# Attention and feed-forward layers on eight cores: the last two weight groups reordered

## The diff under test

In the list of pieces wkv goes ahead of the last two o pieces, and it is loaded without the columns that were stored twice (512 KB in place of 768 KB). VectorE, not GpSimd, makes its low part. TensorE takes the wkv product ahead of `output(G - 2)`, the transposes of k1 inside that output, and the transposes of the feed-forward weight ahead of `output(G - 1)`. Of wq1's low part VectorE makes one half and GpSimd the other, behind the reciprocal root (`power(1)`). The two LoRA factors are loaded into the buffers of the position bias, and two more LoRA products go ahead of the transposes of the rounded x. In layer 3 the matmul that put y into pY is left out: VectorE adds y to pY after the last product, and takes the mean of x3 from that instruction's sum.

```diff
 for _g in range(G):
     PIECES += [(m, _g + 2) for m in "kqv" if _g + 2 < G]
+    PIECES += [("wkv", 0)] if _g == G - 2 else []
     PIECES += [("o", _g)]
-PIECES += [("wkv", 0), ("wq1", 0), ("wo1", 0), ("w1", 0)]
+PIECES += [("wq1", 0), ("wo1", 0), ("w1", 0)]
...
 def lo_on(piece):
 
-    return "pool" if piece[0] in ("wkv", "wq1", "wo1", "w1") else "dve"
+    return "pool" if piece[0] in ("wo1", "w1") else "dve"
...
-        lora_down, lora_up, row_b, wsb = [spare[:, i * D:(i + 1) * D] for i in range(4)]
+        row_b = spare[:, 0:D]
...
+        lora_down, lora_up, wsb = pb[0][:, :], pb[1][:, :], Qsb[:, :]
...
-        kbd = [pair(f"kbd{r}", [P, KVH // 2, P]) for r in range(2)]
-        aT = [pair("aT", [P, GH, P]), kbd[1]]
+        kbd = [[ring[PIECES.index(("wkv", 0)) % N_SPLIT][i][:, r * GC:(r + 1) * GC]
+                .rearrange("p (g k) -> p g k", k=P) for i in range(2)] for r in range(2)]
+        aT = [pair(f"aT{i}", [P, GH, P]) for i in range(2)]
...
         def lo_ready(piece):
+            if piece[0] == "wq1":
+                return wq1_lo, 2
             return place(lo_sem, lo_on, piece)
...
+            wkv_once = wkv.rearrange("p (c j n) -> p c j n", c=DC, j=2)[:, :, :, HALF:KVC // 2]
...
+                       {"wkv": wkv_once, "wq1": wq1, "wo1": wo1, "w1": w1T}[piece[0]])
+                dst = source(piece)
+                if piece[0] == "wkv":
+                    dst = dst.rearrange("p (c j n) -> p c j n", c=DC, j=2)
+                sp.dma_start(dst, src).then_inc(raw_in[i % N_RAW], 16)
...
                 if piece == ("wq1", 0):
-                    sp.wait_ge(w_rounded, 1)
+                    sp.wait_ge(biased, G - 1)
                     sp.dma_start(lora_down, lora_a).then_inc(lora_in, 16)
+                    sp.wait_ge(biased, G)
                     sp.dma_start(lora_up, lora_b).then_inc(lora_in, 16)
                     sp.dma_start(lora_weight[:, :], lora_w).then_inc(loraw_in, 16)
-                    sp.dma_start(row_b, bias1.partition_broadcast(P)).then_inc(bias_in, 16)
+            sp.wait_ge(w_rounded, 1)
+            sp.dma_start(row_b, bias1.partition_broadcast(P)).then_inc(bias_in, 16)
...
             add_mask(0)
             for g in range(1, G):
                 add_mask(g)
-
-            lo(("wkv", 0))
-            lo(("wq1", 0))
-            power(1)
-            pool.wait_ge(rs_done, 2)
-            pool.tensor_scalar(rsq[:, :], rs[1][:, :], 1.0 / QMAX, None, ALU.mult).then_inc(rs_qmax, 1)
 
             pool.wait_ge(block_chain, 4)
             pool.wait_ge(k1_hi, 1)
...
                                        k1[i][:, r, :].bitcast(F32).unsqueeze(1).to_broadcast([P, KVH // 2, P]),
                                        block[:, :].unsqueeze(2).to_broadcast([P, KVH // 2, P]),
                                        ALU.mult).then_inc(kbd_done, 1)
+            power(1)
+            pool.wait_ge(rs_done, 2)
+            pool.tensor_scalar(rsq[:, :], rs[1][:, :], 1.0 / QMAX, None, ALU.mult).then_inc(rs_qmax, 1)
+            pool.wait_ge(*hi_ready(("wq1", 0)))
+            pool.wait_ge(xq_done, 2)
+            for c in (2, 3):
+                cols = slice(c * GC, (c + 1) * GC)
+                ins = pool.tensor_tensor(part(("wq1", 0), 1)[:, cols], source(("wq1", 0))[:, cols],
+                                         part(("wq1", 0), 0)[:, cols].bitcast(F32), ALU.subtract)
+            ins.then_inc(wq1_lo, 1)
             power(2)
...
                 hi(("o", g - 1))
                 evac_q(g + 1)
                 evac_kT(g + 1)
-                hi(("k", g + 2) if g < G - 2 else ("o", G - 2))
+                hi(("k", g + 2) if g < G - 2 else ("wkv", 0))
                 evac_v(g + 1)
                 evac_probs(g)
                 evac_qT(g + 1)
...
                     hi(("q", g + 2))
                     hi(("v", g + 2))
                 else:
-                    hi(("o", G - 1))
+                    hi(("o", G - 2))
             attn_hi(G - 2)
             exps(G - 1)
-            hi(("wkv", 0))
-            evac_probs(G - 1)
-            act.wait_ge(wsb_t, 1)
-            act.wait_ge(w_rounded, 1)
-            copy(wsb, pS[:, :], wsb_out)
-            attn_hi(G - 1)
             act.wait_ge(kv_done, 1)
             copy(k1sb.rearrange("p (r j n) -> p r j n", r=2, j=2),
                  pK[:, 0:P].rearrange("p (r n) -> p r n", r=2).unsqueeze(2).to_broadcast([P, 2, 2, HALF]), k1_out)
             copy(v1[:, :, 0:HD1], pK[:, P:KVN].rearrange("p (g d) -> p g d", g=KVH), v1_out)
+            hi(("o", G - 1))
+            act.wait_ge(k1t_done, 1)
+            copy(k1[0][:, :, :], pQ[:, 0:2 * P].rearrange("p (r n) -> p r n", r=2), k1_hi)
+            evac_probs(G - 1)
+            act.wait_ge(wsb_t, 1)
+            copy(wsb, pS[:, :], wsb_out)
+            attn_hi(G - 1)
             hi(("wq1", 0))
             for i in range(2):
                 evac_ffnT(i)
-
-            act.wait_ge(k1t_done, 1)
-            copy(k1[0][:, :, :], pQ[:, 0:2 * P].rearrange("p (r n) -> p r n", r=2), k1_hi)
-
...
                     scores(g + 1)
             output(G - 3, meanwhile=lambda: scores(G - 1))
             attend(G - 2)
-            output(G - 2)
+
+            pe.wait_ge(k_out, G)
+            pe.wait_ge(*hi_ready(("wkv", 0)))
+            product(pK[:, 0:KVN], cT, weights(("wkv", 0)), kv_done, None, lo_ready(("wkv", 0)))
+
+            def transpose_k1():
+                pe.wait_ge(q_out, G)
+                pe.wait_ge(k1_out, 1)
+                for r in range(2):
+                    mm = pe.transpose(pQ[:, r * P:(r + 1) * P], k1sb[:, r * P:(r + 1) * P], ident[:, :])
+                mm.then_inc(k1t_done, 1)
+
+            output(G - 2, meanwhile=transpose_k1)
             transpose_probs(G - 1)
 
             pe.wait_ge(wscale_done, 1)
...
                                start=True, stop=True)
             mm.then_inc(wsb_t, 1)
             attend(G - 1)
-
-            pe.wait_ge(k_out, G)
-            pe.wait_ge(*hi_ready(("wkv", 0)))
-            pe.wait_ge(*lo_ready(("wkv", 0)))
-            product(pK[:, 0:KVN], cT, weights(("wkv", 0)), kv_done)
-            output(G - 1)
             pe.wait_ge(w_rounded, 1)
             pe.wait_ge(v_out, G)
             pe.wait_ge(pt_out, G)
             for c in range(DC):
                 ffn_transpose(c)
+            output(G - 1)
 
             pe.wait_ge(qT_out, G)
             lora(0, pX)
+            pe.wait_ge(a_lo, G)
+            lora(1, pA)
+            pe.wait_ge(k1_lo, 1)
+            lora(2, pQ)
...
-            pe.wait_ge(q_out, G)
-            pe.wait_ge(k1_out, 1)
-            for r in range(2):
-                mm = pe.transpose(pQ[:, r * P:(r + 1) * P], k1sb[:, r * P:(r + 1) * P], ident[:, :])
-            mm.then_inc(k1t_done, 1)
             pe.wait_ge(wsb_out, 1)
             for c in range(DC):
                 pe.wait_ge(xqt_out, c // 2 + 1)
                 mm = pe.matmul(pS[:, :], xqT[:, c * P:(c + 1) * P], ffnT[:, c, :], start=(c == 0), stop=(c == DC - 1))
             mm.then_inc(ffn_done, 1)
 
-            pe.wait_ge(a_lo, G)
-            lora(1, pA)
-            pe.wait_ge(k1_lo, 1)
-            lora(2, pQ)
             lora(3, pT)
             pe.wait_ge(v1_out, 1)
 
...
-            pe.wait_ge(w1_merged, DC)
             scores1(0)
             transpose_q1(1)
+            pe.wait_ge(w1_merged, DC)
             scores1(1)
-
-            pe.matmul(pY[:, :], ident[:, :], y[:, :], start=True, stop=False)
 
...
-                        mm = pe.matmul(pY[:, :], oT[a][:, c, :], w[b][:, c, :], start=False,
+                        mm = pe.matmul(pY[:, :], oT[a][:, c, :], w[b][:, c, :],
+                                       start=(span == 0 and a == 0 and b == 0 and c == 0),
                                        stop=(span == 1 and a == 1))
...
                 split(("o", g - 1))
                 if g == G - 3:
                     ffn_scales()
-                if g == G - 2:
-                    scale_ffn()
-                    round_ffn()
                 if g < G - 2:
                     split(("k", g + 2))
                     split(("q", g + 2))
-            split(("o", G - 2))
+            split(("wkv", 0))
+            scale_ffn()
             bias_and_max(G - 1)
             attn_lo(G - 2)
+            split(("o", G - 2))
             normalise(G - 1)
+            dve.wait_ge(k1_hi, 1)
+            sub_hi(k1[1][:, :, :], pQ[:, 0:2 * P].rearrange("p (r n) -> p r n", r=2), k1[0][:, :, :], k1_lo)
+            round_ffn()
             split(("o", G - 1))
             attn_lo(G - 1)
 
...
                 dve.tensor_scalar(xqT[:, HALVES[e]], XQT[e][:, HALVES[e]], ROUND, None, ALU.subtract)\
                     .then_inc(xqt_out, 1)
 
-            dve.wait_ge(k1_hi, 1)
-            sub_hi(k1[1][:, :, :], pQ[:, 0:2 * P].rearrange("p (r n) -> p r n", r=2), k1[0][:, :, :], k1_lo)
+            dve.wait_ge(*hi_ready(("wq1", 0)))
```

(26 more changed lines are left out.)

## What the kernel has to compute

```python
# 1: cross attention, 32 heads of 128, context ctx (128 x 512)
h = rmsnorm(LN(x)) * ln_weight
q, k, v = h @ w_q.T, ctx @ w_k.T, ctx @ w_v.T
p = where(mask, softmax(q @ k.T + position_bias), 0)
x = x + LN(x) + (p @ v) @ w_out.T
# 2: feed-forward layer with int8 rounding of rows of weight and of LN(x)
x = x + (round(LN(x) / a_scale) @ round(weight / w_scale).T * a_scale * w_scale).astype(float16)
# 3: attention, 32 query heads of 16, 8 key/value heads
q, k, v = LN(x) @ Wq, ctx @ Wk, ctx @ Wv
x = x + softmax(q @ k.T / 4) @ v @ Wo
# 4: linear layer with bias and 8 LoRA factors of rank 16
x = x + LN(x) @ W.T + bias + sum_n coef[n] * (LN(x) @ lora_A[n].T) @ lora_B[n].T
```

## The kernel as it stood

| | us |
|---|---|
| time, median of 3 runs (lowest to highest) | 188.0 (187.14 to 188.38) |
| profiled execution | 188.94 |
| its span, slowest core / fastest core | 187.0 / 183.7 |
| busy: TensorE, VectorE, ScalarE, GpSimd | 167.4, 141.1, 126.4, 45.0 |

### Its profile

One profiled execution on the slowest core, in us unless ns is written; L12 is line 12 of the kernel. 1 busy time (PEld: TensorE's weight loads), 2 busy tenths in 40 slices (PEclk: granted clock), 3 DMA queues, 4 the chain that ended last, 5 costly groups with the idle time before them and its releaser, 6 DMA issues.

```text
span 187.0 us, 2470 instructions; the slowest of 8 cores (183.7 to 187.0 us)
## 1 busy us (share of the span) xinstructions
PE 167.4 (89%) x889; PEld 132.2 (71%) x889; DVE 141.1 (75%) x162; ACT 126.4 (68%) x213; POOL 45.0 (24%) x46
## 2 busy tenths in 40 slices
PE   5949999899999999999999997996596398999994
PEld 2337868687788888888888875874494247599953
DVE  0557577979998889889889989997705479887472
ACT  2157768999959979979969568976435044798110
POOL 2700200500200200400400110400908387546010
PEclk9987999999999999999999999999969669999999
DMA  6999999999999999999999999967970000000001
GB/s 137 244 277 344 324 336 329 307 324 314 326 301 348 333 329 338 340 316 338 349 319 324 340 326 356 308 217 133 190 286 0 0 0 4 0 0 4 0 0 58
DMA packets 7931, 42.64 MB, mean 228 GB/s; under 512 B 1136, under 2 KB 1392, under 8 KB 3312
## 3 DMA queue, kind: packets, MB, share of 16 engines
q1 hardware_dynamic: 7920, 42.49, 71.8%
HBM read 42.22 MB, written 0.26 MB: 227 GB/s over the span
## 4 chain that ended last, share of the span: by engine, by line
DMA 28%; PE 21%; DVE 20%; ACT 15%; issue 8%; POOL 5%; SPq 1%; DVEq 0%; ACTq 0%
DMA raw<-in_w 23%; DVE w_lo L888 11%; ACT w_hi L396 7%; DMA spare<-in_lnw 5%; PE pK L575 4%; ACT Pr L435 3%; POOL w_lo L356 3%; PE pX L818 3%; POOL w_lo L348 2%; PE pY L842 2%; PE pV L575 1%; PE pQ L803 1%; DVE raw L985 1%; DVE Pr L949 1%; PE pV L803 1%
## 5 line engine op out<-in xcount | busy, mean ns | idle before, releaser
L888 DVE TENSOR_TENSOR w_lo<-raw,w_hi 128x2048 fp32r<-128x2048 f32 x32 | 76.6, 2398 | 10.6 <-ACT w_hi L396 10.5
L396 ACT ACTIVATE w_hi<-raw 128x2048 fp32r<-128x2048 f32 (+1 forms) x39 | 68.5, 1756 | 16.5 <-DMA raw<-in_w 16.1
L364 POOL TENSOR_TENSOR pb<-pb,mb 128x512 f32<-128x512 f32 x8 | 15.1, 1885 | 94.6 <-DMA pb<-in_pos_bias 94.6
L356 POOL TENSOR_TENSOR w_lo<-raw,w_hi 128x512 fp32r<-128x512 f32 x12 | 15.1, 1282 | 10.6 <-ACT w_hi L396 10.6
L435 ACT ACTIVATE Pr<-S,nmax 128x128 f32<-128x128 f32 x32 | 12.4, 391 | 2.2 <-DVE nmax L944 2.2
L575 PE MATMUL pK<-w_hi,cT_hi 128*128 128x512 f32 (+1 forms) x36 | 11.0, 434 | 2.1 <-POOL w_lo L348 2.1
L575 PE MATMUL pK<-w_hi,cT_lo 128*128 128x512 f32 (+1 forms) x36 | 10.5, 420 | 0.0
L575 PE MATMUL pK<-w_lo,cT_hi 128*128 128x512 f32 (+1 forms) x36 | 10.2, 408 | 0.2 <-DVE w_lo L888 0.2
L575 PE MATMUL pV<-w_hi,cT_hi 128*128 128x512 f32 x32 | 9.7, 425 | 0.0
L575 PE MATMUL pV<-w_lo,cT_hi 128*128 128x512 f32 x32 | 8.8, 395 | 0.5 <-DVE w_lo L888 0.5
L634 PEld LDWEIGHTS pA<-PT,V 128*128 128x128 f32 x64 | 8.2, 191 | 1.1 <-ACT PT L396 0.7
(11 more groups left out here) (258 smaller groups left out, 340.2 us busy)
## 6 DMA issues: line engine op xcount, KB each, us to landing
raw<-in_w SPq DMA_DIRECT2D x32, 1024.0 KB, 12.7
pb<-in_pos_bias SPq DMA_DIRECT2D x8, 256.0 KB, 13.0
spare<-in_ffn_w SPq DMA_DIRECT2D x1, 1024.0 KB, 14.4
raw<-in_wq SPq DMA_DIRECT2D x1, 1024.0 KB, 9.6
raw<-in_wo SPq DMA_DIRECT2D x1, 1024.0 KB, 10.6
raw<-in_w1T SPq DMA_DIRECT2D x1, 1024.0 KB, 12.8
raw<-in_wkv SPq DMA_DIRECT2D x1, 768.0 KB, 11.7
y<-in_x SPq DMA_DIRECT2D x1, 256.0 KB, 3.7
```

The lines of the kernel that those rows point to most:

```text
L356: ins = pool.tensor_tensor(part(piece, 1)[:, c * n:(c + 1) * n], src[:, c * n:(c + 1) * n], part(piece, 0)[:, c * n:(c + 1) * n].bitcast(F ...
L364: pool.tensor_tensor(bias, bias, mb[:, :].unsqueeze(1).to_broadcast([P, GH, P]), ALU.add)\
L396: act.activation(dst, src, ACT.Copy).then_inc(said, 1)
L888: dve.tensor_tensor(dst, src, hi.bitcast(F32), ALU.subtract).then_inc(said, 1)
```

## Measured

Run time went down by 2.7%.

The changed kernel took 183.25 us (median of 4 runs, from 182.24 us), the kernel before 187.94 us beside it. The ratio is 0.9732, with a 95% interval from 0.9676 to 0.9788: about 5.0 us less (187.94 x 0.0268). The profiled execution took 182.24 us, with spans from 176.3 to 180.2 us on the eight cores.

The account below looks back on a forecast made before the run. The prediction took the order of work on the engines, not transfers, to bound the kernel where the change acts. Its terms, 1.9 + 2.7 + 1.2 = 5.8 us, led from 188.0 to 182.2 us, range 180.0 to 185.4 us.

Parts of the forecast that it names:

- Layer 1's end: End of layer 1: both wkv delays leave the path (4.9 us), less 1.8 us and 1.2 us for moved work; 1.9 us earlier.
- The wait for the root: Behind layer 1: VectorE's wait for GpSimd's reciprocal root vanishes, GpSimd having finished the k1 blocks by then; 2.7 us.
- Behind the rounded x: Before x2's transposes: k1 transposes and a 1.91 us LoRA product no longer stand between; partly hidden, so about 1.2 us.
- VectorE's half of wq1's low part: Behind layer 1: VectorE's half of wq1 lies under TensorE's product; no separate time was counted.
- The y matmul: Layer 3: leaving it out gives nothing, because the transposes behind waited 0.77 us for ScalarE's exponentials anyway.
- The rival: VectorE reaches the last o piece's low part late; last output 6 us back, about 189 us; slower by over 1%: 0.05.

## Looking back

### Why the prediction was right

**The main cause.** Two waits for GpSimd are gone from the path between layer 1's last attention and the feed-forward result, and with them the stretches that TensorE ran there at half clock. In the kernel before, TensorE waited 2.13 us for GpSimd's low part of wkv, and VectorE waited 2.67 us for a reciprocal root that GpSimd took only behind wq1's low part. Neither wait is left, and the ratio of the times is 0.973 (0.968 to 0.979), 5.0 us less; 182.2 us were forecast, 183.25 us measured. Putting the root back behind wq1's low part, which GpSimd then made whole, brought a wait of 3.60 us back and made the profiled execution 3.3 us longer.

**Layer 1's end, forecast 1.9 us earlier: 1.7 us.** The size came out, but of the parts that made it up one was unseen. The sum held that the wkv product costs TensorE 2.81 us where it stood, and about 1.8 us where it went. The trace shows that 2.81 us was the product at low clock. These lines give the stretch, its length, TensorE's busy time (matmuls), the granted clock and the DMA's share and rate, on two cores of the kernel before, first the slowest, then the quickest:

```profile
134.00:136.00 2.00, 0.33 (x2) 0.95 1.01 291
136.00:138.00 2.00, 2.00 (x11) 0.50 0.93 365
138.00:140.00 2.00, 2.00 (x9) 0.70 0.54 225
```

```profile
132.00:134.00 2.00, 0.41 (x3) 1.00 1.07 340
134.00:136.00 2.00, 2.00 (x16) 1.00 0.90 319
136.00:138.00 2.00, 2.00 (x13) 1.00 0.27 98
```

TensorE had all but stood still in both. On the slowest core the granted clock then fell to 0.50, the lower of its two levels (1.2 GHz; 1.00 is 2.4 GHz), and the product and the start of the last output ran at it; on the other it stayed at 1.00. From the last copy of V to layer 1's statistics four cores of the kernel before took about 18.3 us and four, the slowest among them, about 20 us; in the changed kernel all take 17.5 us, and its product takes 1.4 us. So the gain is 2.4 to 2.6 us where the clock had fallen and 0.7 to 1.0 us where it had not, and it is partly luck that the median of the two groups lies so near the forecast. With the product put back at its late place, but its low part ready, TensorE did it in the same 1.4 us and layer 1 ended only 0.4 us later: it was the wait and the clock behind it that cost, not the place.

The Trainium skill, in "TensorE: Matmul & The Clock Gate", section "What's actually happening", says that a gate sets the array's clock to one of two levels by how busy TensorE has been of late. The trace agrees in part: 0.50 follows an idle stretch on the slowest core, but on the quickest 1.00 follows one as well.

**The wait for the root, forecast 2.7 us: 2.8 us, but for an incomplete reason.** The forecast took it that the wait simply vanishes. With the root alone put first in the kernel before, the wait vanished likewise, and 2.0 of the 2.8 us came back at once: GpSimd's low part of wq1 then ran beside VectorE's scaling of x, from SBUF to SBUF, whose two halves took 1.34 us each in place of 0.35 us. That kernel gained 0.8% (0.15% to 1.4%). With GpSimd made to wait until x was rounded, they took 0.35 us again, and the gain was 1.8% (1.0% to 2.7%). The change has just that wait, and leaves GpSimd only half of wq1; the forecast priced neither.

The Trainium skill, in "SBUF — State Buffer", section "SBUF: two separate sides", says that VectorE's two-port operations and GpSimd's share a pair of ports, which one of them holds for a whole instruction while the other stands. The trace agrees: with the root alone put first, each half of the scaling (1.32 and 1.35 us) ended 0.15 us after one of GpSimd's quarters (1.26 and 1.31 us), while VectorE's operation that reads PSUM took its 0.41 us beside the same work.

**Behind the rounded x, forecast 1.2 us: 0.6 us. This is the step that missed, in its mechanism too.** The forecast counted the transposes of k1 (layer 3's keys) and a LoRA product of 1.91 us as work that had stood between the rounded x and the transposes of x2 (layer 2's output). But 1.91 us was that product at half clock, and at 1.00 it takes 1.02 us. In the kernel before TensorE stood idle for 4.5 us on the slowest core until VectorE had scaled x, and what followed ran at 0.50:

```profile
146.00:148.00 2.00, 0.04 (x1) 0.51 0.00 0
148.00:150.00 2.00, 2.00 (x8) 0.50 0.00 0
150.00:152.00 2.00, 2.00 (x5) 0.50 0.00 0
```

From ascale (the scale by which x is rounded) to the scaling of the feed-forward result the kernel before took 4.46 us, at a mean granted clock of 0.50 to 0.62 by core. With only the root put first and wq1's low part held back until x was rounded, so with the k1 transposes in their old place, the clock stayed at 1.00 on two cores, and there the stretch took 3.3 us. On one of them:

```profile
141.11 0.21 DVE L1035 TENSOR_SCALAR ascale<-amax,rsq 128x1 f32<-128x1 f32 x1
...
142.75 0.38 PE L739 MATMUL pQ<-ident,xn 128*128 128x128 f32 x2
143.48 0.81 PE L744 MATMUL pS<-ffnT,PT 128*128 128x512 bf16 x3 [0.35 <-DVE PT L1044]
...
144.40 0.75 DVE L1052 SCALAR_TENSOR_TENSOR Ksb<-spare,ascale,pS 128x512 f16<-128x512 f32 x1 [0.39 <-PE pS L744]
```

The k1 transposes (pQ) end there before VectorE has rounded the second half of x, and TensorE waits 0.35 us more, so at full clock they cost nothing. The changed kernel has a clock of 1.00 there on all eight cores and takes 3.67 us, 0.8 us less than before, but about 0.4 us more than those two cores. VectorE's half of wq1's low part, which was forecast to lie under TensorE's product, sticks out:

```profile
142.74 1.50 DVE L882 TENSOR_TENSOR w_lo<-raw,w_hi 128x1024 fp32r<-128x1024 f32 x1
142.86 0.81 PE L742 MATMUL pS<-ffnT,PT 128*128 128x512 bf16 x3 [0.56 <-DVE PT L1039]
...
144.16 0.73 DVE L1048 SCALAR_TENSOR_TENSOR Ksb<-Qsb,ascale,pS 128x512 f16<-128x512 f32 x1
```

The product ends at 143.67 us, and the scaling stands right behind the half, without a wait for TensorE.

The way on to the transposes of x2 became 0.9 us shorter. VectorE has the first half of the centred x2 ready 0.24 us sooner (2.18 us after the scaling began, in place of 2.42 us beside GpSimd's k1 blocks; the centring also reads PSUM now, and the two were not separated). The rest is the clock again: on the two cores of the kernel before that had 1.00 in this stretch, TensorE's transposes followed 0.15 us behind that half, as in the changed kernel, although three LoRA products stood ahead of them; on the six others, at a mean clock of 0.67 to 0.78, they followed 0.7 to 1.2 us behind. What moving the products ahead gave by filling TensorE's idle time, and so by keeping the clock, was not run by itself.

The next stretch, wq1's product, became 1.1 us longer. With the LoRA products gone TensorE stands idle for some 2 us ahead of the transposes of x2, and on five of eight cores its clock falls to 0.50 shortly before that product or in it, which stretches it from 4.8 us to between 5.9 and 6.25 us. With eight matmuls of no use in that gap the stretch took 4.9 us on all eight cores, and the ratio fell to 0.958 (0.950 to 0.966). The 0.6 us by which this term was too large is most of what the forecast of 5.8 us was too large.

**The y matmul, forecast nothing: 0.1 us.** The stretch from the first scores to the end takes 27.65 us before and 27.52 us after. The transposes behind the matmul had waited 0.77 us for ScalarE's exponentials, and now wait 1.23 us.

**The rival.** That VectorE would reach the last o piece's low part too late did happen in small: TensorE waits 0.92 us for aT_lo, the low part of the last group's attention, which stands behind that low part, and the low part took 3.13 us in place of 2.28 us while GpSimd made the k1 blocks. So GpSimd still works beside the path, and without that overlap nearly all of the 0.92 us would be gone (an estimate from these rows: 3.13 - 2.28 = 0.85 us). It stayed far from the 6 us that were needed.

### What to carry to other kernels

A wait of TensorE can cost its own length and also what runs behind it at half clock, here a product of 2.81 us in place of 1.4 us and a LoRA product of 1.91 us in place of 1.02 us. Before booking a gain for moving work off TensorE, look at the clock that its rows show, and at the gap that the move opens elsewhere. When work of GpSimd is moved off a path, look at what VectorE does from SBUF to SBUF at its new place: taking a root's wait away, 2.8 us, gave only 1.4 us until GpSimd's next work was also held back.

### What was not expected of the hardware

VectorE's scaling of 128x256 values from SBUF to SBUF took 0.35 us alone and 1.34 us beside GpSimd's subtraction, and GpSimd suffers as well: a k1 block took 1.04 us alone and 3.08 us beside VectorE's low part. In one execution of one program the granted clock fell on some cores and not on others after like idle time, on five of eight in the changed kernel's wq1 product; the slowest core was one of the five.
